# Other orders of ScalarE, TensorE, VectorE and GpSimd in a two-step loop, and the first pair's second product in fp32

## The edit

Before, the first pair's down product was split like the others; now its units 0 to 3 are fp32 too, so no high and low parts of h are made for it, and the high and low parts of the down matrix, needed from the second pair on, are made in two portions in steps 4 and 5. Five of the six scalings of the down matrix stand in step 3 on POOL, the sixth in step 4. On ACT `center2`/`normalize2` of both tiles of a pair stand in even steps, `times_bias` of the odd tile moves behind the second quarter of the even step, and in odd steps `silu(a, 1)` and `silu(a, 2)` stand ahead of `center1` and `normalize1`. On DVE `skip_product` stands behind `residual1` in even steps, and ahead of `statistics1` in odd ones. On PE `turn_x` moves in both kinds of step, and `sum_skip` in even ones.

```diff
--- before.py
+++ after.py
@@ -58,6 +58,16 @@
 def units(pair, done):
 
     return pair // 2 * NU + done
+
+
+def has_split_down(pair):
+
+    return pair is not None and pair > 0
+
+
+def parts(pair, done):
+
+    return (pair // 2 - 1) * SPLIT + done
 
 
 def landed(h):
@@ -381,7 +391,7 @@
                                         ).then_inc(quarter_masked, 1)
 
             def h_low(pair, u):
-                pool.wait_ge(h_hi_ready, pair // 2 * SPLIT + u + 1)
+                pool.wait_ge(h_hi_ready, parts(pair, u + 1))
                 nc.gpsimd.tensor_tensor(h_lo[:, u, :], h_all[:, u, :], h_hi[:, u, :].bitcast(F32), ALU.subtract
                                         ).then_inc(h_lo_ready, 1)
 
@@ -418,46 +428,46 @@
 
             mask_quarter(2, 0)
             c_low(4)
+            inverse_std2(0)
             mask_quarter(2, 1)
-            inverse_std2(0)
             skip_terms(3)
+            add_skip(2)
+            mask_quarter(2, 2)
             inverse_std2(1)
-            mask_quarter(2, 2)
-            add_skip(2)
 
             mask_quarter(3, 0)
             inverse_std1(4)
+            scale_down(0)
             mask_quarter(3, 1)
             v_low(4)
             skip_terms(4)
+            scale_down(1)
             mask_quarter(3, 2)
             add_skip(3)
-            h_low(0, 0)
+            scale_down(2)
             c_low(5)
-            h_low(0, 1)
+            scale_down(3)
             inverse_std1(5)
             v_low(5)
             inverse_std2(2)
-            scale_down(0)
-            scale_down(1)
+            scale_down(4)
 
             for k in range(EARLY + 1, LAST + 1):
                 a, b = first_half(k), second_half(k)
                 mask_quarter(k, 0)
                 if k == 4:
-                    scale_down(2)
-                    scale_down(3)
+                    scale_down(5)
+                if has_split_down(b):
+                    h_low(b, 2)
                 if b is not None:
-                    h_low(b, 2)
                     skip_terms(k + 1)
                 else:
                     c_low(upcoming(k))
                 mask_quarter(k, 1)
+                if has_split_down(b):
+                    h_low(b, 3)
                 if b is not None:
-                    h_low(b, 3)
                     inverse_std1(upcoming(k))
-                    if k == 4:
-                        scale_down(4)
                     c_low(upcoming(k))
                 else:
                     skip_terms(k + 1)
@@ -471,8 +481,6 @@
                 v_low(upcoming(k))
                 inverse_std2(k - 1)
                 add_skip(k)
-                if k == 4:
-                    scale_down(5)
 
         @block.scalar
         def _(act):
@@ -584,6 +592,11 @@
                 nc.scalar.activation(stk[:, s, :, :].rearrange("p b l -> p (b l)").rearrange("p (r n) -> p r n", n=P),
                                      ident[:, :].unsqueeze(1).broadcast_to([P, BQ * L // P, P]), ACT.Copy, scale=0.0
                                      ).then_inc(stk_zeroed[s], 1)
+
+            def down_high(n):
+                act.wait_ge(wd_scaled, 2 * (n + 1))
+                nc.scalar.activation(wd_hi[:, 2 * n:2 * n + 2, :], wd[:, 2 * n:2 * n + 2, :], ACT.Copy
+                                     ).then_inc(wd_hi_ready, 1)
 
             def h_high(pair, u):
                 act.wait_ge(h_ready, units(pair, u + 1))
@@ -638,79 +651,78 @@
             take_quarter(2, 1)
             normalize2(0)
             take_quarter(2, 2)
+            xT_high(0)
+            gate_up_high(3)
             center2(1)
             normalize2(1)
-            xT_high(0)
-            gate_up_high(3)
 
             take_quarter(3, 0)
             spread_cT(3)
+            act.wait_ge(wd_loaded, 3 * 16)
+            act.wait_ge(tanh_ready, 1)
+            nc.scalar.activation(wd_s[:, :], wd_s[:, :], ACT.Copy, scale=tanh_g[:, 1:2]).then_inc(wd_s_ready, 1)
+            take_quarter(3, 1)
             xT_high(1)
             center1(4)
-            take_quarter(3, 1)
             normalize1(4)
             v_high(4)
             times_bias(4)
-            act.wait_ge(wd_loaded, 3 * 16)
-            act.wait_ge(tanh_ready, 1)
-            nc.scalar.activation(wd_s[:, :], wd_s[:, :], ACT.Copy, scale=tanh_g[:, 1:2]).then_inc(wd_s_ready, 1)
             silu(0, 0)
             take_quarter(3, 2)
-            h_high(0, 0)
             c_high(5)
             gate_up_high(4)
             silu(0, 1)
-            h_high(0, 1)
             silu(0, 2)
             center1(5)
             normalize1(5)
             v_high(5)
-            center2(2)
-            normalize2(2)
-            times_bias(5)
 
             for k in range(EARLY + 1, LAST + 1):
                 a, b = first_half(k), second_half(k)
                 if b is not None:
                     silu(b, 3)
-                take_quarter(k, 0)
-                if b is not None:
-                    h_high(b, 2)
+                    take_quarter(k, 0)
+                    if has_split_down(b):
+                        h_high(b, 2)
+                    center2(k - 2)
+                    normalize2(k - 2)
+                    if has_split_down(b):
+                        h_high(b, 3)
+                    take_quarter(k, 1)
+                    times_bias(upcoming(k - 1))
+                    spread_cT(k)
                     xT_high(k - 2)
-                    h_high(b, 3)
-                else:
-                    c_high(upcoming(k))
-                spread_cT(k)
-                take_quarter(k, 1)
-                if k == 4:
-                    act.wait_ge(wd_scaled, SPLIT)
-                    nc.scalar.activation(wd_hi[:, :, :], wd[:, 0:SPLIT, :], ACT.Copy).then_inc(wd_hi_ready, 1)
-                if b is not None:
                     c_high(upcoming(k))
                     silu(b, 4)
                     center1(upcoming(k))
                     take_quarter(k, 2)
                     silu(b, 5)
+                    if k == 4:
+                        down_high(0)
                     normalize1(upcoming(k))
                     v_high(upcoming(k))
+                    center2(k - 1)
+                    normalize2(k - 1)
+                    times_bias(upcoming(k))
                 else:
+                    take_quarter(k, 0)
+                    c_high(upcoming(k))
+                    spread_cT(k)
                     xT_high(k - 2)
+                    take_quarter(k, 1)
+                    if k == 5:
+                        down_high(1)
                     take_quarter(k, 2)
                     if a is not None:
                         silu(a, 0)
                         h_high(a, 0)
+                        silu(a, 1)
                     center1(upcoming(k))
                     if a is not None:
-                        silu(a, 1)
+                        h_high(a, 1)
+                        silu(a, 2)
                     normalize1(upcoming(k))
-                    if a is not None:
-                        h_high(a, 1)
                     v_high(upcoming(k))
-                center2(k - 1)
-                if a is not None:
-                    silu(a, 2)
-                normalize2(k - 1)
-                times_bias(upcoming(k))
 
         @block.vector
         def _(dve):
@@ -811,6 +823,11 @@
                     dve.wait_ge(res_free[s], 16 * (pair // 2))
                 nc.vector.tensor_tensor(res[:, s, :], unit_ps[:, s, 0:L], x1[:, (pair + s) % XSLOTS, :], ALU.add
                                         ).then_inc(res_ready, 1)
+
+            def down_low(n):
+                dve.wait_ge(wd_hi_ready, n + 1)
+                nc.vector.tensor_tensor(wd_lo[:, 2 * n:2 * n + 2, :], wd[:, 2 * n:2 * n + 2, :],
+                                        wd_hi[:, 2 * n:2 * n + 2, :].bitcast(F32), ALU.subtract).then_inc(wd_lo_ready, 1)
 
             def gate_up_low(n):
                 dve.wait_ge(wgu_hi_ready, n + 1)
@@ -856,12 +873,12 @@
             statistics2(0)
             mask_most(2, 1)
             residual1(1)
+            skip_product(2)
+            mask_most(2, 2)
             statistics2(1)
-            mask_most(2, 2)
+
+            mask_most(3, 0)
             xT_low(0)
-            skip_product(2)
-
-            mask_most(3, 0)
             statistics1(4)
             xT_low(1)
             mask_most(3, 1)
@@ -880,38 +897,39 @@
                 a, b, r = first_half(k), second_half(k), remainder(k)
                 if b is not None:
                     times_up(b, 2)
-                mask_most(k, 0)
-                if b is not None:
+                    mask_most(k, 0)
                     times_up(b, 3)
-                if r is not None:
-                    residual2(r, 0)
-                    residual2(r, 1)
-                if k == 4:
-                    gate_up_low(4)
-                mask_most(k, 1)
-                if b is not None:
+                    if k == 4:
+                        gate_up_low(4)
```

(54 more changed lines are left out.)

## What the kernel has to compute

```python
x = x + tanh(g_xattn) * xattn(layernorm(x), k, bias, x1=ctx, x2=ctx, num_heads=8)
x = x + tanh(g_ffn) * ffn(layernorm(x), gate_w, up_w, down_w, gate_s, up_s, down_s)

# xattn, per batch b and group h, i and j over the 8 heads
kv[i, j] = v[i] * x2[j]                        # along L = 256
y[i, j]  = causal_conv(kv[i, j], k[h]) + kv[i, j] * bias[h, i]
out[j]   = sum_i y[i, j] * x1[i]
# ffn: 256 -> 704 -> 256, weights in (-1, 0, 1) with a scale for each row
out = ((silu((x @ gate_w.T) * gate_s) * ((x @ up_w.T) * up_s)) @ down_w.T) * down_s
```

## The kernel as it stood

| | |
|---|---|
| median of 3 | 239.87 us (239.03 to 244.23) |
| profiled execution: time, span | 240.9 us, 239.1 us |
| mean granted TensorE clock | 0.957 |
| busy: PE, PEld | 206.2 (86%), 163.3 (68%) |
| busy: DVE, ACT, POOL | 167.8 (70%), 127.5 (53%), 155.8 (65%) |

### Profiler output for the unedited kernel

One profiled execution on the slowest core, in us unless ns is written; L12 is line 12 of the kernel. 1 busy time (PEld: TensorE's weight loads), 2 busy tenths in 40 slices (PEclk: granted clock), 3 DMA queues, 4 the chain that ended last, 5 costly groups with the idle time before them and its releaser, 6 DMA issues.

```text
span 239.1 us, 6318 instructions
## 1 busy us (share of the span) xinstructions
PE 206.2 (86%) x2418; PEld 163.3 (68%) x2418; DVE 167.8 (70%) x305; ACT 127.5 (53%) x280; POOL 155.8 (65%) x192
## 2 busy tenths in 40 slices
PE   7557677986499999998999899999999999999894
PEld 7433443865386869686868687786868696878783
DVE  6877796996828688667868777868686877643331
ACT  3656655856634575548553766266745734443340
POOL 7777786689966579656965697757865755350130
PEclk9855997999979999999999999999999999999999
DMA  5789574334153042514153244402321201000101
GB/s 151 267 283 297 190 250 161 101 122 156 44 172 117 3 154 92 191 53 153 65 163 109 66 134 151 141 22 77 103 69 45 69 0 47 1 3 0 47 0 44
DMA packets 22213, 25.77 MB, mean 108 GB/s; under 512 B 2664, under 2 KB 18088, under 8 KB 22056
## 3 DMA queue, kind: packets, MB, share of 16 engines
q1 hardware_dynamic: 21616, 24.85, 31.7%
q10 hardware_dynamic: 568, 0.53, 0.7%
HBM read 10.69 MB, written 2.10 MB: 53 GB/s over the span
## 4 chain that ended last, share of the span: by engine, by line
PE 57%; POOL 14%; ACT 10%; DVE 9%; issue 8%; ACTq 0%; POOLq 0%; DVEq 0%
PE out_ps L963 15%; PE unit_ps L919 10%; PE unit_ps L921 8%; PE unit_ps L920 8%; PE unit_ps L1029 6%; PE g_ps L940 6%; POOL A L379 4%; POOL h_lo L385 3%; PE out_ps L986 3%; ACT gate L574 3%; DVE A L763 2%; ACT Gs L539 2%; POOL rstd L332 2%; POOL rstd L339 2%; ACT h_hi L590 2%
## 5 line engine op out<-in xcount | busy, mean ns | idle before, releaser
L763 DVE TENSOR_TENSOR A<-g_ps,ins 128x1536 f32<-128x1536 f32 x48 | 84.2, 1754 | 20.0 <-PE g_ps L940 19.8
L379 POOL TENSOR_TENSOR A<-Gs,ins 128x512 f32<-128x512 f32 x48 | 63.7, 1327 | 35.9 <-ACT Gs L539 35.9
L919 PE MATMUL unit_ps<-xT_hi,wgu_hi 128*128 128x256 f32 x176 | 52.9, 301 | 6.8 <-DVE xT_lo L797 3.0
L963 PE MATMUL out_ps<-A,cT_wide 128*32 128x128 f32 (+1 forms) x1024 | 51.2, 342 | 0.5 <-DVE skip L778 0.5
L920 PE MATMUL unit_ps<-xT_lo,wgu_hi 128*128 128x256 f32 x176 | 49.4, 281 | 0.0
L921 PE MATMUL unit_ps<-xT_hi,wgu_lo 128*128 128x256 f32 x176 | 49.4, 281 | 0.0
L804 DVE SCALAR_TENSOR_TENSOR h<-unit_ps,scal,gate 128x256 f32<-128x256 f32 (+1 forms) x48 | 23.2, 483 | 26.1 <-ACT gate L574 25.9
L940 PE MATMUL g_ps<-c_stk,v_stk 32*128 32x128 f32 (+1 forms) x512 | 28.4, 318 | 14.2 <-DVE A L763 8.9
L385 POOL TENSOR_TENSOR h_lo<-h,h_hi 128x256 fp32r<-128x256 f32 x32 | 23.5, 736 | 25.6 <-ACT h_hi L590 25.6
L919 PEld LDWEIGHTS unit_ps<-xT_hi,wgu_hi 128*128 128x128 f32 x176 | 33.1, 188 | 10.1 <-DVE xT_lo L797 4.0
L963 PEld LDWEIGHTS out_ps<-A,cT_wide 128*32 128x32 f32 x1024 | 28.9, 113 | 15.8 <-issue 5.5
(11 more groups left out here) (70 smaller groups left out, 299.4 us busy)
## 6 DMA issues: line engine op xcount, KB each, us to landing
ins<-packed SPq DMA_DIRECT2D x29, 256.0 KB, 3.2
c_stk<-c_sp SPq DMA_DIRECT2D x48, 128.0 KB, 2.1
v_stk<-v_sp SPq DMA_DIRECT2D x48, 128.0 KB, 2.1
out<-res SPq DMA_DIRECT2D x16, 128.0 KB, 2.1
wgu<-gate_up SPq DMA_DIRECT2D x1, 1408.0 KB, 7.2
wd<-down SPq DMA_DIRECT2D x1, 640.0 KB, 4.8
ins<-packed ACTq DMA_DIRECT2D x2, 256.0 KB, 4.7
ins<-packed SPq DMA_DIRECT2D x2, 128.0 KB, 2.6
```

The lines of the kernel that those rows point to most:

```text
L379: nc.gpsimd.tensor_tensor(by_batch(A[:, a_slot(h, w), RG - 1, :], w), by_batch(Gs[:, w, :], w), T(h, w).unsqueeze(1).broadcast_to([P, n, B ...
L763: nc.vector.tensor_tensor(by_batch(A[:, a_slot(h, w), 0:RG - 1, :].rearrange("p r n -> p (r n)"), w), by_batch(g_ps[:, 0:RG - 1, :].rearra ...
L919: nc.tensor.matmul(dest, w_hi, a_hi, start=first, stop=False)
L963: last = nc.tensor.matmul(out_ps[rg * QUAD:(rg + 1) * QUAD, mb * P:L], w_at, A[:, a_slot(h, w), rg, n * width:(n + 1) * width], start=((mb ...
```

## Timing with the edit

The kernel now needs 5.5% less time.

| | before | after |
|---|---|---|
| median of 4 runs | 242.05 us (239.03 to 244.53) | 227.02 us (224.89 to 229.48) |
| span of the profiled execution | 239.1 us | 225.4 us |
| mean granted clock in it | 0.957 | 0.955 |

The ratio is 0.945, 95% interval 0.932 to 0.958: faster, by 13 us on the 239.87 us measured first. The median lies just under the low end of the forecast range, 227.5 us.

The account below looks back on a forecast made before the run. TensorE was taken to set the end from about 64 us on, so only its waits and the first pair's extra could be won: 239.9 - 3.9 (first pair) - 5 (later pairs) = 231.0 us, range 227.5 to 235.5.

Parts of the forecast that it names:

- Later pairs: Loop after the first pair: about half of TensorE's 9.8 us of waits for h, quarter copies and xT goes, -5 us.
- two reasons that did not come true: Later pairs: DVE's 1.75 us mask ends last before the second scores; a skip product stands ahead of the second times_up.
- First pair: Down product of the first pair: scaling wait -3.4 us, slow passes -1.1 us, fp32 +0.6 us, together -3.9 us.
- the scaling's place: First pair: with five of six scalings in step 3, TensorE's wait for POOL's fifth should go, -3.4 us.
- The slow passes: First down product: without the idle gap, twelve passes at about 0.21 us instead of 0.12 go, about 1.1 us.
- Fp32 for a split product: First down product: fp32 takes 0.43 us where three split passes take 0.36; eight products cost +0.6 us.
- The strongest way to the other side: Loop: ACT's later bias product delays POOL's skip terms, 1 us or so in seven pairs, 243 us; slower by over 2%: 0.04.

Follow-up runs that it names:

- new orders alone: The change without its first pair: first down product split and down matrix scaled in steps 3 and 4 as before; 232.79 us, ratio 0.963 to the kernel before.
- new first pair alone: The change with loop orders of ScalarE, VectorE and TensorE put back, written-out steps 2 and 3 still new; 235.68 us, ratio 0.975 to before.

## Review

### Why the prediction was right in direction, and too small

The cause of the measured outcome: TensorE lost nearly all its named waits. In each pair's period of the loop it waited three times (0.34 us for the low part of the transposed x, 0.53 us for h, 0.49 us for ScalarE's copy of the last quarter of the scores); after the change it is busy for all 24.00 us of a period that had 25.47. Over the five periods between step 5 and step 15 that makes 7.3 of the 13.7 us between the two traces. Another 5.7 us lie ahead of them, mostly at the first pair's down product, and 0.7 us behind. With the new orders alone the kernel took 232.79 us (0.963 of before), with the new first pair alone 235.68 us (0.975), with both 227.02 us (0.945).

**Later pairs.** The prediction added up 9.8 us of TensorE's waits (3.5 for h, 3.3 for the quarter copy, 3.0 for the transposed x) and expected half of them to go, -5 us. This is the term that was mis-sized. 1.7 us are left, 8.1 us went, and what is left are the three waits of the last pair, which the kernel before has as well: no wait for one of these three is left ahead of it, apart from 0.38 us for h at the first down product. With the orders alone the span of the trace fell by 7.4 us (239.1 to 231.7) and the median by 9 us (241.84 to 232.79, with the kernel before run beside it).

The half was held back for two reasons that did not come true. VectorE's mask was to end last ahead of the second scores: it starts at 101.98 us and takes 1.76 us, so it ends 0.2 us before the scores at 103.91 us, as TensorE has 0.63 us of skip sum and 1.43 us of mix to do ahead of them, where it had 1.43 us and a 0.37 us turn. That is a narrow margin: 0.2 us later, and the mask would have ended last. The skip product ahead of the second `times_up` (the product of gate and up that makes h) was to bring a wait for h back. With `silu(1)` and the turn put back behind, that wait was there, 0.92 us a pair. But the change moves `silu(1)` up as well, `times_up` starts at 99.27 us, and unit 3 follows at 99.79 us without a gap.

I had read each move against the old timeline of the other engines. Three releasers held TensorE one behind the other, and putting one back costs more than it cost before. With the second normalisation back in the odd step, the wait for the quarter copy is 0.73 us in place of 0.49, as TensorE now comes to it sooner. With the turn and `silu(1)` back, the wait for h is 0.92 us in place of 0.53, as VectorE's skip product now stands ahead of what ScalarE needs, and takes 0.39 us.

**First pair.** The forecast was -3.9 us: -3.4 for the wait for POOL's fifth scaling of the down matrix, -1.1 for slow passes behind it, +0.6 for fp32. These terms came out about right: the wait before the product fell by 3.0 us (3.41 us for POOL's scaling, 0.38 us for h after), and the other two terms stand under the slow passes and fp32 below. But the traces differ by 5.7 us up to step 5, and with this part alone the median fell by 6.2 us (241.84 to 235.68). What the prediction put at nothing is a wait earlier in step 4, 1.20 us for a normalised tile; it is gone after the change, and so are the 0.90 us for a quarter copy behind it, which were counted among the 9.8 us. Both are closed by the loop's orders, as they are gone with the new orders alone too. But closing them alone wins nothing up to step 5: the wait for POOL's scaling then grew from 3.41 to 5.73 us. The lead at step 5 is 4.4 us with the first pair alone and 5.7 us with both.

The reason given was the scaling's place, and that was half of it. With the scalings early but the product split, TensorE still idled 2.45 us ahead of it, for the last low part of h on POOL; with the product in fp32 but the scalings late it idled 2.48 us for the scaling. POOL had one queue of both, and in step 4 the change leaves one of its six such operations (two low parts of h and four scalings). A third part is in no term of the forecast: before, one of POOL's masks in this queue took 2.25 us instead of 1.27, beside a VectorE subtraction that the split product needed (the lines are in the last section).

**The slow passes.** At this place the clock did behave as forecast. Behind the 3.41 us wait the granted clock was 0.65 of full speed from 64 to 68 us; twelve passes took 0.21 us in place of 0.12 and one fp32 product 0.75 in place of 0.43, together 1.4 us. After the change, with 0.38 us of idle time, the clock was 1.00. But the profiled execution after lost as much elsewhere: from 38 to 46 us its clock was 0.50, 0.50, 0.50 and 0.85 in windows of 2 us, where before it was 0.50, 0.67, 1.00 and 1.00, and the mean clock of both is the same (0.957 and 0.955). Of the other six kernels, with nearly the same program up to there, one had the long slow stretch too, four a short one like the kernel before's, and one had it at 28 to 32 us instead. So the 1.1 us cannot be booked as won in that pair of traces, and without the longer stretch the lead at step 5 would be larger than 5.7 us: two kernels with the new first pair and a short stretch reached the third mask of step 5 at 69.42 and 70.69 us, against 71.50, although each had a part of the new orders taken out.

**Fp32 for a split product, +0.6 us.** This held about. In fp32 the trace has two instructions of 0.215 us for a product; twenty of them are 4.3 us, and 24 split passes of 0.12 with four such instructions are 3.7 us. The trace shows 4.61 us, and 4.48 us with the first pair alone. The Trainium skill (FP8 and Floating Point Precision, TensorE Precision Notes) counts four passes through the array for true fp32; by that, with 256 columns at 2.4 GHz, a product takes 0.43 us by estimate, and the trace agrees with 0.43.

**The strongest way to the other side, 243 us,** was the bias product behind the second quarter on ScalarE, holding POOL's skip terms. That wait exists (POOL waited 0.9 us in all for it, five times), but POOL has idle time in the period (18.25 busy of 24.00 us) and TensorE never waited for POOL there. With the new orders alone it stood on the path: POOL waited 0.88 us for the bias product in step 4, ahead of the scaling for which TensorE waited.

### What to carry to other kernels

Where an engine is 95% busy in a steady loop and its few idle gaps each have a different releaser, reckon with all of them at once: closing one brings the engine sooner to the next, and moves that look bad alone (work ahead of a needed operation) can be free beside another. A gap in front of one fixed late releaser swallows what is won ahead of it, so look for it before ordering the rest. And when two kinds of work for one product share an engine's queue, ask for each alone whether the wait would be gone.

### What the runs showed of the hardware

The clock of the first down product went with the idle time ahead of it. The window of 64 to 68 us of the kernel before, and those of 40 to 44, 60 to 64 and 64 to 68 us of the change (us; busy us (x instructions) of PE, PEld, DVE, ACT, POOL; granted clock; DMA share and GB/s):
```profile
64.00:68.00 4.00, 2.78 (x13) 2.81 (x14) 2.79 (x7) 1.89 (x4) 4.00 (x6) 0.65 0.18 62
```
```profile
40.00:44.00 4.00, 4.00 (x45) 2.63 (x44) 2.26 (x4) 2.58 (x6) 3.75 (x5) 0.50 0.11 37
60.00:64.00 4.00, 3.62 (x17) 3.06 (x17) 3.80 (x8) 3.00 (x7) 3.64 (x6) 1.00 0.15 52
64.00:68.00 4.00, 4.00 (x42) 2.33 (x41) 2.57 (x4) 2.47 (x6) 3.05 (x4) 1.00 0.67 217
```
Of the four kernels that waited there, the three with a split product (2.45, 3.41 and 5.73 us) then began it at 0.21 us a pass, the 1.2 GHz level, and the one in fp32 (2.48 us) took 6.24 us for it in place of 4.61; the two that waited under 0.4 us and the two that did not wait ran it at full clock. An idle stretch of about 2 us does not decide it everywhere: in step 4, behind 1.88 us for the normalised tile and 0.90 us for a quarter copy, the clock fell to 0.50 (from 56 to 58 us, with the first pair alone), and behind 1.92 us for a quarter copy it stayed at 1.00 (with the second normalisation back in the odd step). The Trainium skill (TensorE: Matmul & The Clock Gate, What's actually happening) says that the throttled level is the default and activity releases it, and that how many slow passes there are varies from run to run. The traces agree with both: while the first down product ran on, its passes went from 0.21 to 0.12 us, and four executions of the change had mean clocks of 0.940, 0.954, 0.955 and 0.969, the one with the highest clock being the fastest (224.89 us) and the one with the lowest the slowest (229.48 us).

A POOL operation can take over twice its time beside a VectorE one. In the kernel with the split first pair and early scaling, POOL's low part of h took 1.72 us (0.72 to 0.74 us otherwise) beside VectorE's subtraction for the down matrix, which has two SBUF inputs (start us, us, what):
```profile
56.68 1.52 DVE L911 TENSOR_TENSOR wd_lo<-wd,wd_hi 128x1024 fp32r<-128x1024 f32 x1
```
It ended 0.6 us behind that one's end. In the kernel before it is one of POOL's masks (1.27 us at its next turn), and VectorE's subtraction for the same matrix:
```profile
60.94 2.25 POOL L379 TENSOR_TENSOR A<-Gs,ins 128x512 f32<-128x512 f32 x1
```
```profile
60.71 1.35 DVE L897 TENSOR_TENSOR wd_lo<-wd,wd_hi 128x1024 fp32r<-128x1024 f32 x1 [1.25 <-ACT wd_hi L687]
```
POOL ran without a gap from there to the fifth scaling, so by estimate (2.25 less 1.27) up to 1.0 us of TensorE's 3.41 us wait came from this overlap; no run takes it out alone. The Trainium skill (SBUF — State Buffer, SBUF: two separate sides) describes a port pair that VectorE with two SBUF inputs and GpSimd hold in turn, the other fully blocked. By that rule POOL waits for VectorE's end and then does its own work, and both traces agree: 58.20 and 0.7 us give 58.9 against an end at 58.80, and 62.06 and 1.27 us give 63.3 against 63.19.
